# A reservoir, an FFN and an attention in one kernel: startup loads put in another order, the last groups scheduled anew

## Chip, cores and metric

The kernel runs on one core of a Trainium2 chip. The metric is the device time of one execution in microseconds, lower is better. On the core, TensorE (PE) multiplies matrices, VectorE (DVE), ScalarE (ACT) and GpSimd (POOL) work on vectors, and SyncE (SP) issues most DMAs; the engines run side by side and wait for each other by semaphores. A name with an L is a line of the kernel before.

## The reference, cut to what matters

B=32 sequences of T=64 steps with N=512 values run through a recurrence, then a feed-forward layer with ternary weights, an attention within each sequence, and a last product in 8-bit floats.

```python
def derivative(q, p, drive, coupling, bias):          # recurrence, one of 4 stages of RK4
    i_couple = tanh(q) @ coupling.T
    return q - q ** 3 / 3.0 - p + drive + i_couple + bias, EPSILON * (q + ALPHA - BETA * p)
# 64 steps of RK4 from q0 = p0 = cond_2048, drive = x[:, t]; q and p are clipped to +-20 after each
def bitlinear158(x, w):                               # w1: 512 -> 2048, w2: 2048 -> 512
    xn = simple_rmsnorm(x)
    xq = activation_quant(xn)                         # round(xn * 127 / max|xn|) * max|xn| / 127
    return einsum(xq, weight_quant(w))                # round(w / mean|w|) clipped to +-1
x = x + bitlinear158(gelu(bitlinear158(q_trace, w1)), w2)
def attention(x, emb):                                # 16 heads of 32
    scale, shift = split(emb @ W_emb + b_emb)
    q, k, v = (rms_norm(x, g_norm) * (1 + scale) + shift) @ W_qkv
    o = softmax(rms_norm(q, g_q) @ rms_norm(k, g_k).T * 32 ** -0.5) @ v
    return o + o @ W_out
x = x + fp8_linear(attention(x, cond_2048), weight, bias)   # scales are max|.| over the whole tensor
```

## The kernel before

**Staging.** The 64 steps go in 16 groups of 4. A group has 16 slots, one for each RK4 stage of each step. The kernel is a pipeline over groups: in pass n the recurrence of group n runs, beside it the up product and the GELU of group n-1 (`up`), the down product, the residual and the AdaLN of group n-2 (`down`), and the QKV product with the norms of the heads of group n-3 (`att`). A pass has a kind: 0 to 2 fill the pipeline and are unrolled, kind 3 is a loop over n = 3 to 14, kind 15 (`last`) is again unrolled, and kinds 16 (G), 17 (G+1) and 18 (G+2) drain it with no recurrence left: kind 16 has up of group 15, down of 14, att of 13; kind 17 has down of 15 and att of 14; kind 18 has att of 15. After it come 16 pairs of sequences in the attention, and then the fp8 product and the outputs.

**A slot.** The state lies as 128 partitions x 128: partition 32j+b holds columns 128j to 128j+127 of sequence b. In each slot ScalarE takes tanh of the transposed state in two halves (L715), TensorE does 16 coupling products of 32 partitions (L1161, `PS<-W_c,tanhT`; the profile counts float32 products twice, x32), VectorE adds the product to what is ready beforehand (`rest`; or `cubic` alone) and writes the next state (L947) and transposes it in halves (L953), after which tanh can begin again. That circle is serial over all 256 slots. What can be summed ahead of the coupling is: the cubic term (L899), linear terms of older states (`lin`, L866), and their sum `rest` (L917). In the slots of `LINEAR_ON_PE` TensorE adds the linear terms into the same PSUM bank by 4 more products (L1210 to L1224), and VectorE then leaves `rest` out and adds `cubic` alone.

**Between the circles** each engine does its share of up, down and att. TensorE's is in tables by slot (`UP`, `DOWN`, `OLDER`, `NEWER`: parts of the up product, of the down product, and of the QKV product of the older and newer half of a group). Each engine's program is in the order in which it is written here; nothing reorders it.

**Scale factors.** GpSimd makes, for each group and level, the factors of the 8-bit rounding in `scales()` (L428 to L441): six small operations, the last of which are `k[5]` (L439, the factor that is put back after a product) and `k[4]` (L441, the factor that rounds). ScalarE's `round_h` (L619) and `round_q` wait for all six, as does `gelu` (L606), which needs `k[5]`. In the loop `scales()` for `h` runs in slot 13, `round_h(1, 0)` stands in slot 14 ahead of the tanh of slot 15, and the q clip of the group's end follows.

**Startup.** SP loads the state and the coupling matrix `W_c` (4 transfers of 256 KB), then group 1's drive, then `w1`, `wf`, `w2` and the small tensors. ScalarE issues group 0's four drive transfers of 64 KB. GpSimd adds the bias to the drive of step 0 (L422) and then to that of steps 1 to 3 (L424). The ternary weights are made within groups 0 and 1: ScalarE takes magnitudes (L556, 1.9 us each) and signs, VectorE and TensorE sum, in fixed slots.

**The drain.** The last step's state is gathered by four transfers of SP into `q_tok` (L348), rounded, transposed, and taken through up, down, AdaLN (`x2`, transposed by ScalarE into `x2T`), QKV and the norms of the heads; its values go to DRAM by four stores of SP and come back as `v_pair` by four loads (`load_v`, L284), and only then ScalarE loads the table of exp (L723) and the attention begins. `W_out` is loaded on SP ahead of the `x_tok` rows of kind 16.

## Time and profile before

| | |
|---|---|
| median of 3 runs | 821.33 us (818.93 to 822.32) |
| the profiled execution: its own time, its span | 819.43 us, 817.6 us |
| mean granted TensorE clock | 0.998 of full speed |
| TensorE, VectorE, ScalarE, GpSimd busy | 768.3, 675.8, 493.9, 265.2 us |

A row of a timeline reads: start in us from the span's start, duration, engine, line, operation, written tile <- read tiles, shape, and how many instructions follow each other (x2), then in brackets the idle time of that engine just before, and the work that released it. Matmul rows include a pipeline's run-out, so they overlap. Releasers are inferred from semaphores.

### The profile page before, as it was taken

How to read it: one execution, taken by the hardware profiler on the slowest of the kernel's cores; microseconds unless marked ns; L12 is line 12 of the kernel's file. 1: busy time of each engine (PE TensorE's matmuls, PEld its weight loads, DVE VectorE, ACT ScalarE, POOL GpSimd, SP SyncE). 2: the span in 40 equal slices, each digit the busy share in tenths (PEclk: the TensorE clock that was granted, in tenths of full speed). 3: DMA queues.
4: the chain of work that ended last, by engine and by line, in shares of the span. 5: the costliest groups of instructions: out<-in, count | busy, mean ns of one | idle time of the engine just before them, and what ended most of it. 6: DMA issues, size and time to landing. Idle time of an engine off the chain costs nothing.

```text
span 817.6 us, 48005 instructions
## 1 busy us (share of the span) xinstructions
PE 768.3 (94%) x18726; PEld 558.4 (68%) x18726; DVE 675.8 (83%) x2783; ACT 493.9 (60%) x1350; POOL 265.2 (32%) x435
## 2 busy tenths in 40 slices
PE   3879799999999999999999999999998999999986
PEld 2545567777777777777777777777774557888862
DVE  3789899989899999999899999999883247777757
ACT  1688666666676767666776766666775523233225
POOL 2002223354335253354435253444435331000000
PEclk9999999999999999999999999999999999999999
DMA  6953111111111111111111011111113114322105
GB/s 164 353 185 142 32 48 37 26 47 36 44 29 51 27 46 42 31 47 36 45 30 50 24 49 45 28 47 32 35 32 93 43 47 115 87 70 71 50 1 206
DMA packets 57745, 53.56 MB, mean 66 GB/s; under 512 B 10856, under 2 KB 44520, under 8 KB 57064
## 3 DMA queue, kind: packets, MB, share of 16 engines
q1 hardware_dynamic: 56868, 50.63, 20.8%
q8 instruction: 148, 2.42, 1.2%
q10 hardware_dynamic: 708, 0.33, 0.2%
q14 instruction: 21, 0.17, 0.1%
HBM read 34.15 MB, written 12.58 MB: 57 GB/s over the span
## 4 chain that ended last, share of the span: by engine, by line
PE 78%; DVE 8%; DMA 4%; ACT 3%; issue 3%; POOL 2%; SPq 2%; DVEq 0%; ACTq 0%; POOLq 0%
PE PS L1161 70%; DMA big<-in_w_T 3%; PE PS L1307 2%; PE PS L1361 2%; PE PS L1257 2%; DMA arena<-in_x 1%; PE PS L1278 1%; PE PS L1386 1%; ACT wo L556 1%; POOL small L460 1%; DVE small L965 1%; DVE big L1146 1%; DVE z L947 1%; DVE qT L953 1%; DMA x_tok<-in_x 1%
## 5 line engine op out<-in xcount | busy, mean ns | idle before, releaser
L1161 PE MATMUL PS<-W_c,tanhT 128*32 128x128 f32 x8192 | 275.2, 274 | 10.1 <-ACT tanhT L715 8.4
L1161 PEld LDWEIGHTS PS<-W_c,tanhT 128*32 128x32 f32 x8192 | 221.0, 110 | 41.9 <-ACT tanhT L715 35.4
L1161 PE MATMUL PS<-W_x,arena 128*32 128x256 f32 (+1 forms) x3088 | 210.6, 381 | 1.4 <-ACT arena L638 1.4
L715 ACT ACTIVATE tanhT<-qT 128x64 f32<-128x64 f32 x510 | 102.2, 247 | 160.2 <-DVE qT L953 158.7
L1161 PEld LDWEIGHTS PS<-W_x,arena 128*32 128x32 f32 (+1 forms) x3088 | 97.9, 110 | 43.4 <-issue 2.2
L460 POOL TENSOR_TENSOR small<-small,minus_half 128x16 f32<-128x16 f32 x32 | 95.2, 2975 | 3.6 <-POOL small L456 2.0
L953 DVE STREAM_TRANSPOSE qT<-z 128x64 f32<-128x64 f32 x384 | 69.7, 219 | 0.0
L1161 PE MATMUL PS<-wo,r1T 128*32 128x512 bf16 x1024 | 67.3, 379 | 0.7 <-issue 0.4
L1161 PE MATMUL PS<-wo,arena 128*32 128x512 bf16 x1024 | 67.0, 379 | 0.0
L899 DVE SCALAR_TENSOR_TENSOR cubic<-sq,z 128x128 f32<-128x128 f32 x192 | 54.6, 284 | 14.8 <-ACT sq L549 14.7
L1161 PE MATMUL PS<-wo,W_c 128*128 128x256 f32 x256 | 62.3, 389 | 0.0
L549 ACT ACTIVATE sq<-z 128x128 f32<-128x128 f32 x192 | 56.4, 294 | 0.0
L619 ACT ACTIVATE arena<-arena,round_c,small 128x512 f32<-128x512 f32 x64 | 49.9, 805 | 9.1 <-POOL small L441 9.1
L947 DVE SCALAR_TENSOR_TENSOR z<-PS,cubic 128x64 f32<-128x64 f32 x216 | 38.4, 219 | 18.0 <-PE PS L1161 15.8
L1161 PEld LDWEIGHTS PS<-wo,W_c 128*128 128x128 f32 x256 | 46.3, 190 | 6.8
L490 POOL TENSOR_TENSOR p_b<-p_a,z 128x128 f32<-128x128 f32 x48 | 21.9, 457 | 85.5 <-PE PS L1161 38.4
L606 ACT ACTIVATE arena<-PS,small 128x512 f32<-128x512 f32 x64 | 43.3, 677 | 7.5 <-PE PS L1161 6.8
L432 POOL TENSOR_SCALAR small<-small 128x1 f32<-128x1 f32 x32 | 9.0, 280 | 113.2 <-DVE small L973 84.9
L1161 PEld LDWEIGHTS PS<-wo,r1T 128*32 128x32 bf16 x1024 | 30.1, 97 | 22.1 <-issue 2.4
L965 DVE TENSOR_REDUCE small<-arena 128x1 f32<-128x512 f32 x64 | 43.3, 677 | 1.6 <-ACT arena L606 1.6
L723 ACT ACTIVATE W_x<-W_x 128x1024 f32<-128x1024 f32 x16 | 16.9, 1057 | 45.6 <-DVE W_x L1065 45.6
L1161 PE MATMUL PS<-lin,ident 128*32 128x128 f32 x752 | 39.2, 275 | 5.3 <-DVE z L947 5.0
(151 smaller groups left out, 1393.2 us busy)
## 6 DMA issues: line engine op xcount, KB each, us to landing
big<-in_w_T SPq DMA_DIRECT2D x2, 4096.0 KB, 18.1
q_tok<-q_ring SPq DMA_DIRECT2D x256, 16.0 KB, 1.8
x_tok<-in_x SPq DMA_DIRECT2D x64, 64.0 KB, 2.0
x_dram<-x SPq DMA_DIRECT2D x64, 64.0 KB, 1.7
v_dram<-v_tok SPq DMA_DIRECT2D x64, 64.0 KB, 1.7
W_x<-v_dram SPq DMA_DIRECT2D x64, 64.0 KB, 2.5
big<-x_dram SPq DMA_DIRECT2D x16, 256.0 KB
out_y<-big SPq DMA_DIRECT2D x16, 256.0 KB, 2.0
```

What stands on the lines that cost most here:

```text
L460: nc.gpsimd.tensor_tensor(rms_qk[:, hs], var_qk[:, hs], minus_half[:, :], ALU.pow).then_inc(S["qk_rms"], 1)
L490: nc.gpsimd.tensor_tensor(p_b[:, :], p_a[:, :], z[2][:, :], ALU.add).then_inc(S["p_b_ready"], 1)
L549: nc.scalar.activation(sq[:, :], cur, ACT.Square, scale=SQUARE[stage]).then_inc(S["square_ready"], 1)
L606: nc.scalar.activation(h[:, N * c:N * c + N], ps_up[c % 2], ACT.Gelu, scale=k_q[5]).then_inc(S["gelu_done"], 1)
L619: nc.scalar.activation(hc, hc, ACT.Identity, scale=k_h[4], bias=round_c[:, :]).then_inc(S["h_rounded"], 1)
L715: nc.scalar.activation(tanhT[:, half(i)], qT[:, half(i)], ACT.Tanh, scale=(IN_SCALE[1:] + [1.0])[stage]).then_inc(S["tanh_ready"], 1)
L723: nc.scalar.activation(expo[m], expo[m], ACT.Exp).then_inc(S["exp_ready"], 1)
L899: nc.vector.scalar_tensor_tensor(out=cubic[:, :], in0=sq[:, :], scalar=LIFT[stage], in1=cur, op0=ALU.subtract, op1=ALU.mult).then_inc(S["c ...
L947: nc.vector.scalar_tensor_tensor(out=new[:, half(i)], in0=ic[:, half(i)], scalar=OUT_SCALE[stage], in1=to[:, half(i)], op0=ALU.mult, op1=s ...
L953: nc.vector.transpose(qT[:, half(i)], new[:, half(i)]).then_inc(S["qT_ready"], 1)
L965: nc.vector.tensor_reduce(mx_h[:, c:c + 1], h[:, N * c:N * c + N], AX, ALU.max, apply_absolute_value=True).then_inc(S["h_absmax"], 1)
L1161: return nc.tensor.matmul(o, a, b, start=start, stop=stop)
```

## The change

**Startup.** ScalarE issues one transfer (step 0 of group 0, 64 KB) instead of four of 64 KB each; SP waits until `W_c` has landed and then issues steps 1 to 3 of group 0, `w1`, `wf`, and only then group 1's drive. GpSimd adds the bias to step 0 on its arrival, and that of steps 1 to 3 after slot 0. **Weight preparation.** ScalarE's magnitudes go from slots 6 to 9 and 12 to 15 to slots 7 to 10 and 13 to 16, what depends on them a slot later; the last weight's quantisation (4 operations of VectorE) goes from slots 28 to 31 to kind 17. **The slots.** Slot 2 leaves `LINEAR_ON_PE`, so VectorE sums `rest` there and TensorE does 4 products fewer, in 14 groups. `scales()` makes `k[4]` before `k[5]`; the roundings wait for five operations, GELU and the residual for six. **The drain.** The last gather is split between SP and ScalarE, the stores and the first loads of the values too, where ScalarE waits for all stores and then issues two loads before its table of exp. `x2T` of the last group has a home of its own (in `drive`), VectorE rounds parts 1 and 3 of the last `h` and copies one half of `hT`; the tables of kinds 16 to 18 are new, with all 16 down parts of the last group in one slot; `W_out` is loaded later on SP; two products that kept TensorE busy in kind 18 are gone.

On VectorE, slot 2 of a looped group: `lin4b` and `lin` are linear sums, `cubic` the cube term, L947 and L992 the write of the next state. Before:

```order
L953 STREAM_TRANSPOSE qT<-z 128x64
L216 REGISTER_ALU
L953 STREAM_TRANSPOSE qT<-z 128x64
L866 SCALAR_TENSOR_TENSOR lin4b<-z,lin4a 128x128
L216 REGISTER_ALU
L899 SCALAR_TENSOR_TENSOR cubic<-sq,z 128x128
L866 SCALAR_TENSOR_TENSOR lin<-z,lin4b 128x128
L871 TENSOR_TENSOR p_c<-p_b,z 128x128
L947 SCALAR_TENSOR_TENSOR z<-PS,cubic 128x64 x2
```

After (its lines are those of the changed kernel, here and below):

```order
L998 STREAM_TRANSPOSE qT<-z 128x64
L218 REGISTER_ALU
L998 STREAM_TRANSPOSE qT<-z 128x64
L911 SCALAR_TENSOR_TENSOR lin4b<-z,lin4a 128x128
L218 REGISTER_ALU
L944 SCALAR_TENSOR_TENSOR cubic<-sq,z 128x128
L962 SCALAR_TENSOR_TENSOR rest<-lin,cubic 128x128
L911 SCALAR_TENSOR_TENSOR lin<-z,lin4b 128x128
L916 TENSOR_TENSOR p_c<-p_b,z 128x128
L218 REGISTER_ALU
L992 SCALAR_TENSOR_TENSOR z<-PS,rest 128x64 x2
```

The sum `rest` now stands between `cubic` and the write, which reads `rest`.

On GpSimd, the factors of `h` in slot 13 of a looped group; `small` holds them, the last two rows of 128x1 are `k[5]` and `k[4]` before, `k[4]` and `k[5]` after. Before:

```order
L432 TENSOR_SCALAR small<-small 128x1
L434 TENSOR_TENSOR small<-small,minus_half 128x1
L436 TENSOR_SCALAR small<-small 128x1
L438 TENSOR_TENSOR small<-small,minus_one 128x1
L439 TENSOR_SCALAR small<-small 128x1
L441 TENSOR_SCALAR small<-small 128x1
L492 TENSOR_TENSOR p_c<-p_b,z 128x128
```

After:

```order
L456 TENSOR_SCALAR small<-small 128x1
L458 TENSOR_TENSOR small<-small,minus_half 128x1
L460 TENSOR_SCALAR small<-small 128x1
L462 TENSOR_TENSOR small<-small,minus_one 128x1
L464 TENSOR_SCALAR small<-small 128x1
L465 TENSOR_SCALAR small<-small 128x1
L218 REGISTER_ALU x3
L516 TENSOR_TENSOR p_c<-p_b,z 128x128
```

The rows look alike, and only the meaning of the last two differs: L464 now writes `k[4]`, L465 `k[5]`.

On TensorE, from the transposes of the last group's rounded `h` into its down product; `ident_h,arena` are transposes, `W_x,arena` the QKV product of older groups, `wo` the down product. Before:

```order
L1257 MATMUL PS<-ident_h,arena 32x128 x32
L1161 MATMUL PS<-W_x,arena 32x256 x8
L1257 MATMUL PS<-ident_h,arena 32x128 x32
L1161 MATMUL PS<-W_x,arena 32x256 x12
L1161 MATMUL PS<-wo,arena 32x512 x32
L1161 MATMUL PS<-W_x,arena 32x256 x4
L1161 MATMUL PS<-wo,arena 32x512 x16
L1161 MATMUL PS<-W_x,arena 32x256 x4
L1161 MATMUL PS<-wo,arena 32x512 x16
L1232 MATMUL PS<-ident_h,arena 32x128 x16
L1161 MATMUL PS<-W_x,arena 32x256 x4
L1161 MATMUL PS<-wo,r1T 32x512 x32
```

After:

```order
L1229 MATMUL PS<-W_x,arena 32x256 x8
L1335 MATMUL PS<-ident_h,arena 32x128 x32
L1229 MATMUL PS<-W_x,arena 32x256 x12
L1229 MATMUL PS<-wo,arena 32x512 x32
L1229 MATMUL PS<-W_x,arena 32x256 x12
L1229 MATMUL PS<-wo,arena 32x512 x16
L1229 MATMUL PS<-W_x,arena 32x256 x12
L1229 MATMUL PS<-wo,arena 32x512 x16
L1306 MATMUL PS<-ident_h,arena 32x128 x16
L1229 MATMUL PS<-W_x,arena 32x256 x12
L1229 MATMUL PS<-wo,r1T 32x512 x64
```

The QKV products of the group before move ahead of the last transposes, and nothing but transposes stands around the down product of the last group, which is one row of 64 instead of pieces among QKV products.

The diff, cut to its core:

```diff
+        x2T_last = drive[:, :, :].rearrange("p t n -> p (t n)").rearrange("p (c t) -> p c t", c=KC)
...
-        LINEAR_ON_PE = (2, 3, 4, 5, 6, 7, 8, 12)
+        LINEAR_ON_PE = (3, 4, 5, 6, 7, 8, 12)
...
+        def store_v(eng, n, t):
+            eng.dma_start(v_dram[:, bass.ds(n * TS + (t - 3 * TS), 1), :].rearrange("b t d -> (b t) d"),
+                          v_tok[B * t:B * t + B, :]).then_inc(S["v_stored"], 16)
+
+        def gather_last(eng, columns):
+            for j in columns:
+                eng.dma_start(q_tok[B * (TS - 1):B * TS, NJ * j:NJ * j + NJ],
+                              q_ring[B * j:B * j + B, TS - 1, :]).then_inc(S["q_gathered"], 16)
...
-            load_drive(1)
+
+            sp.wait_ge(S["ld_coupling"], 16 * J)
+            for j in range(J):
+                sp.dma_start(drive_raw[B * j:B * j + B, 1:TS, :], x[:, 1:TS, NJ * j:NJ * j + NJ]
+                             ).then_inc(S["drive_loaded"], 16)
             sp.dma_start(w1_raw.rearrange("p (c n) -> p c n", c=KC),
...
+            load_drive(1)
...
-                if kind == G:
-                    wait(sp, "ic_ready", G * SLOTS)
-                    sp.dma_start(W_o[:, :, :], W_out.rearrange("(c p) n -> p c n", p=P)).then_inc(S["ld_wout"], 16)
...
-                if rec:
+
+                    for t in range(2 if kind == G + 2 else TS):
+                        store_v(sp, n, t)
+                if rec and not last:
                     gather(TS - 1)
+                if last:
+
+                    hold(sp, ("q_clipped", step_of(n, TS)))
+                    gather_last(sp, (0, 1))
+                if kind == G:
+                    wait(sp, "ic_ready", G * SLOTS)
+                    sp.dma_start(W_o[:, :, :], W_out.rearrange("(c p) n -> p c n", p=P)).then_inc(S["ld_wout"], 16)
...
-            for m in range(2):
-                load_v(sp, m, m)
+            load_v(sp, 0, 0, (0,))
+            load_v(sp, 1, 1)
...
-            pool.wait_ge(S["drive_loaded"], 16 * J)
+            pool.wait_ge(S["ld_drive"], 16)
             nc.gpsimd.tensor_tensor(drive[:, 0, :], drive_raw[:, 0, :], bias_N[:, :], ALU.add
                                     ).then_inc(S["first_drive"], 1)
-            nc.gpsimd.tensor_tensor(drive[:, 1:TS, :], drive_raw[:, 1:TS, :],
-                                    bias_N[:, :].unsqueeze(1).broadcast_to([P, TS - 1, NJ]), ALU.add
-                                    ).then_inc(S["drive_ready"], 1)
+
+            def rest_of_first_drives():
+                pool.wait_ge(S["drive_loaded"], 16 * J)
+                pool.wait_ge(S["ic_ready"], 1)
+                nc.gpsimd.tensor_tensor(drive[:, 1:TS, :], drive_raw[:, 1:TS, :],
+                                        bias_N[:, :].unsqueeze(1).broadcast_to([P, TS - 1, NJ]), ALU.add
+                                        ).then_inc(S["drive_ready"], 1)
...
-                nc.gpsimd.tensor_scalar(k[5], k[2], 1.0 / 127, mean, ALU.mult, ALU.mult).then_inc(S[name], 1)
                 hold(pool, (name, base + 4))
                 nc.gpsimd.tensor_scalar(k[4], k[3], 127.0, k[1], ALU.mult, ALU.mult).then_inc(S[name], 1)
+                nc.gpsimd.tensor_scalar(k[5], k[2], 1.0 / 127, mean, ALU.mult, ALU.mult).then_inc(S[name], 1)
...
+                    if kind == 0 and s == 0:
+                        rest_of_first_drives()
...
-            for j in range(J):
-                act.dma_start(drive_raw[B * j:B * j + B, :, :], x[:, 0:TS, NJ * j:NJ * j + NJ]
-                              ).then_inc(S["drive_loaded"], 16)
+            act.dma_start(drive_raw[:, 0, :], x[:, 0, :].rearrange("b (j n) -> j b n", j=J)
+                          ).then_inc(S["ld_drive"], 16)
...
-                if 6 <= s < 6 + SUMS:
-                    magnitudes(0, s - 6)
-                if 12 <= s < 12 + SUMS:
-                    if s == 12:
+                if 7 <= s < 7 + SUMS:
+                    magnitudes(0, s - 7)
+                if 13 <= s < 13 + SUMS:
+                    if s == 13:
...
-                    magnitudes(1, s - 12)
+                    magnitudes(1, s - 13)
...
-                    wait(act, "h_scale", at(n, level, 6, 6))
+                    wait(act, "h_scale", at(n, level, 6, 5))
...
+                    if kind == G + 1:
+                        wait(act, "dp_4_ready", G * TS)
+                    else:
...
+                    nc.scalar.activation((x2T_last if kind == G + 1 else x2T)[:, :, :], ps_T4.rearrange("p (c t) -> p c t", c=KC), ACT.Copy
...
-                    if att and s == 0:
+                    if att and s == (2 if kind == G + 1 else 0):
                         square_qk(0)
-                    if att and s == 4:
+                    if att and s == (8 if kind == G + 1 else 4):
                         square_qk(1)
+                    if kind == G + 2 and s == 5:
+
+                        keep_qkT(1, n - 1)
+                        keep_v(n - 1)
                     if att and s == 11:
                         keep_qkT(0)
-                    if att and s == 13:
+                    if att and s == (15 if kind == G + 2 else 13) and kind != G + 1:
                         keep_v()
-                    if att and s == 14:
+                    if att and s == 14 and kind != G + 1:
                         keep_qkT(1)
 
-                    if down and s == 0:
+                    if down and s == 0 and kind != G + 1:
                         round_h(2, 3)
                     if down and s == 1:
                         keep_hT(0)
-                    if down and s == 3:
+                    if down and s == 3 and kind != G + 1:
...
-                        round_h(1, 1)
+                        if kind != G:
+                            round_h(1, 1)
                         round_h(1, 2)
...
+                if last:
+                    wait(act, "q_rounded", at(n, 1, 1, 1))
+                    wait(act, "q_absmax", at(n, 1, 1, 1))
+                    wait(act, "q_clipped", step_of(n, TS))
+                    gather_last(act, (2, 3))
...
+            act.wait_ge(S["v_ready"], G)
+            for t in range(2, TS):
+                store_v(act, G + 2, t)
+            act.wait_ge(S["v_stored"], 16 * TS * G)
+            load_v(act, 0, 0, (1,))
...
-                if 28 <= s < 28 + KC:
-                    if s == 28:
-                        dve.wait_ge(S["wf_step"], KC + 4)
-                    nc.vector.tensor_scalar(wf_q[:, s - 28, :], wf_raw[:, s - 28, :], wf_scale, None, ALU.mult,
-                                            saturate=False).then_inc(S["wf_step"], 1)
...
+                def round_last_h(c):
+
+                    wait(dve, "h_scale", at(n, 1, 6, 5))
+                    hc = h[:, N * c:N * c + N]
+                    nc.vector.tensor_scalar(hc, hc, k_h[4], ROUND_LOW, ALU.mult, ALU.add).then_inc(S["h_rounded_dve"], 1)
+
+                def keep_last_hT():
+                    wait(dve, "hT_ps", at(n, 2, 2, 2))
+                    wait(dve, "down_ready", at(n, 2, 1, 0))
+                    nc.vector.tensor_scalar(hT[:, FC // 2:FC, :], ps_T4h.rearrange("p (c t) -> p c t", c=FC // 2),
+                                            -LIFT16, None, ALU.add).then_inc(S["hT1_ready"], 1)
...
+                    if kind == G + 1 and 2 <= s < KC + 2:
+
+                        quantise_last_weight(s - 2)
+                    if kind == G and s == 13:
+                        head_norm(1)
                     if up and s == 13:
                         total_h()
+                    if kind == G and s == 14:
+                        round_last_h(1)
+                        round_last_h(3)
+                    if kind == G + 1 and s == 0:
+                        keep_last_hT()
 
                     if att and s == 1:
                         head_sums(0)
-                    if att and s == 4:
+                    if att and s == (8 if kind == G + 1 else 4):
                         head_norm(0)
-                    if att and s == 5:
+                    if att and s == {G + 1: 10, G + 2: 3}.get(kind, 5):
...
+            OLDER = {G: {0: (10, 12), 1: (12, 15), 3: (15, 18), 4: (18, 21), 5: (21, 24)},
+                     G + 1: {0: (10, 12), 6: (12, 16), 12: (16, 18), 15: (18, 24)},
+                     G + 2: {11: (16, 20), 14: (20, 24)}}
+            NEWER = {G + 1: {13: (0, 8), 14: (8, 16)}}
+            DOWN_LAST = {1: (0, FC)}
...
+                    if kind == G and s == 12:
+                        transpose_qk(1)
+                    if kind == G and s == 15:
+                        transpose_h(1, 0)
+                    if kind == G + 1 and s == 11:
                         transpose_qk(0)
```

## Rows read from the trace of the kernel before

**Rows 1.** The page: busy time of the engines (part 1), granted TensorE clock by slice (part 2).
```profile
PE 768.3 (94%) x18726; PEld 558.4 (68%) x18726; DVE 675.8 (83%) x2783; ACT 493.9 (60%) x1350; POOL 265.2 (32%) x435
...
PEclk9999999999999999999999999999999999999999
```

**Rows 2.** Timeline of the start: us, duration, engine, line, operation, tiles [idle before <-releaser].
```profile
11.44 0.45 POOL L422 TENSOR_TENSOR arena<-arena,bias_N 128x128 f32<-128x128 f32 x1 [7.31 <-DMA arena<-in_x]
12.01 1.19 DVE L770 SCALAR_TENSOR_TENSOR v<-p_st,arena 128x128 f32<-128x128 f32 x2 [6.42 <-POOL arena L422]
...
13.54 1.96 PE L1161 MATMUL PS<-W_c,tanhT 128*32 128x128 f32 x32
```

**Rows 3.** The tile W_c in the first 16 us: its four transfers.
```profile
DMA to landing us min/median/max: 4.7/6.1/7.9
```

**Rows 4.** Timeline of ScalarE in the first two groups.
```profile
29.15 1.91 ACT L556 ACTIVATE wo<-big 128x2048 bf16<-128x2048 f32 x1 [1.14 <-DMA big<-in_w_T]
...
49.30 0.38 ACT L715 ACTIVATE tanhT<-qT 128x64 f32<-128x64 f32 x2
...
52.72 0.39 ACT L715 ACTIVATE tanhT<-qT 128x64 f32<-128x64 f32 x2
...
58.20 0.40 ACT L715 ACTIVATE tanhT<-qT 128x64 f32<-128x64 f32 x2 [0.43 <-DVE qT L953]
...
60.70 0.40 ACT L715 ACTIVATE tanhT<-qT 128x64 f32<-128x64 f32 x2 [0.86 <-DVE qT L953]
```

**Rows 5.** Timeline of ScalarE at the end of the second group.
```profile
94.81 0.81 ACT L619 ACTIVATE arena<-arena,round_c,small 128x512 f32<-128x512 f32 x1 [2.13 <-POOL small L441]
```

**Rows 6.** Timeline around the last slots of two groups in the loop.
```profile
316.90 0.35 DVE L947 SCALAR_TENSOR_TENSOR q_raw<-PS,rest 128x64 f32<-128x64 f32 x2
...
350.12 0.64 POOL L439 TENSOR_SCALAR small<-small 128x1 f32<-128x1 f32 x1
...
350.85 0.51 POOL L441 TENSOR_SCALAR small<-small 128x1 f32<-128x1 f32 x1
350.93 1.48 PE L1161 MATMUL PS<-W_x,arena 128*32 128x256 f32 x24
...
351.40 0.82 ACT L619 ACTIVATE arena<-arena,round_c,small 128x512 f32<-128x512 f32 x1 [0.48 <-POOL small L441]
...
352.74 0.29 DVE L899 SCALAR_TENSOR_TENSOR cubic<-sq,z 128x128 f32<-128x128 f32 x1 [0.42 <-ACT sq L549]
...
353.75 0.35 DVE L947 SCALAR_TENSOR_TENSOR q_raw<-PS,rest 128x64 f32<-128x64 f32 x2
```

**Rows 7.** Timeline of TensorE and VectorE in slots 2 and 10 of that group.
```profile
322.26 0.39 PE L1161 MATMUL PS<-lin,ident 128*32 128x128 f32 x8
...
322.48 1.05 PE L1161 MATMUL PS<-W_c,tanhT 128*32 128x128 f32 x32
...
322.58 0.29 DVE L899 SCALAR_TENSOR_TENSOR cubic<-sq,z 128x128 f32<-128x128 f32 x1 [0.37 <-ACT sq L549]
...
323.67 0.36 DVE L947 SCALAR_TENSOR_TENSOR z<-PS,cubic 128x64 f32<-128x64 f32 x2 [0.40 <-PE PS L1161]
...
341.07 0.28 DVE L899 SCALAR_TENSOR_TENSOR cubic<-sq,z 128x128 f32<-128x128 f32 x1
341.45 0.29 DVE L917 SCALAR_TENSOR_TENSOR rest<-lin,cubic 128x128 f32<-128x128 f32 x1
```

**Rows 8.** Timeline of the drain and the start of the attention.
```profile
612.21 2.85 SPq L348 DMA_DIRECT2D q_tok<-q_ring  x4
...
644.09 0.75 DVE L979 SCALAR_TENSOR_TENSOR x<-PS,small,x_tok 128x512 f32<-128x512 f32 x1 [0.82 <-PE PS L1161]
...
665.09 1.28 ACT L723 ACT_TABLE_LOAD   x1
...
665.22 0.91 PE L1161 MATMUL PS<-big 32*64 32x64 f32 x64 [0.87 <-ACT big L657]
...
668.68 1.06 ACT L723 ACTIVATE W_x<-W_x 128x1024 f32<-128x1024 f32 x1 [2.31 <-DVE W_x L1065]
```

105 lines of the change are left out of this document (59 added, 46 removed).

## The prediction, made before the changed kernel had run

> **What bounds the kernel now.** I read the page's busy times first: TensorE is busy 94% of the span, VectorE 83%, with the clock at full speed in every slice [rows 1]. That alone would say "take products off TensorE". But the recurrence is a circle of tanh, coupling, state, transpose over 256 slots, and TensorE's other products only fill its gaps, so I then read, by timelines, which wait ends last in the stretches that the change touches: the startup, a few slots of the first groups, two slots of a looped group, and the drain. A looped group takes 36.85 us (353.75 less 316.90, the same write one group apart) [rows 6]; there are 14 like it, so 0.3 us in a group is worth 4 us. Times of the trace are in the profiled execution's own scale (819.43 us); the median of the shown runs lies 1.9 above it. I sum against 819.43.
>
> **Startup: -3.7 us.** TensorE's first coupling row starts at 13.54. Before it, the chain is drive landed, GpSimd bias at 11.44, VectorE's first sum at 12.01, which takes 1.19 us because GpSimd's second bias addition, for steps 1 to 3, runs beside it [rows 2]; and `W_c` lands 7.9 us after issue for the slowest of its four transfers [rows 3], at about 11.1. So both inputs arrive together, and drive was the later. The change takes 192 KB of group 0's drive and, till `W_c` has landed, also group 1's drive (256 KB) out of the way of 1 MB of `W_c` and 64 KB of drive. Of the roughly 1.5 MB that shared the link until 11.1, at least 448 KB are gone and `w1` (1 MB) can't start beside it. Taking the 7.9 us as all bandwidth gives 7.9 x 0.7 = 5.5; as 2 us of fixed latency (an estimate: the shortest transfer of the four took 4.7) with the rest in proportion to bytes it is 6.1. I take `W_c` landed at 9.3. The small transfer lands well before; the GpSimd addition (0.45) and VectorE's sum at half the price (0.5, an estimate: one operation of that shape takes 0.29 [rows 7], two follow) are done before 9.4. TensorE starts at about 9.8 against 13.5. Bounds: -2.9 if each transfer keeps the mean latency of 6.1 after a later issue, -4.8 if the first lands as fast as the shortest, 4.7 [rows 3]. Here a rule bears on it: VectorE's 1.19 us beside a GpSimd operation fits the Trainium skill, "SBUF — State Buffer", section "SBUF: two separate sides": the two engines' shared ports are an exclusive lock, for a whole instruction.
>
> **Groups 0 and 1: -1.25 us.** Slots 7 to 10 in place of 6 to 9: ScalarE waits 1.14 for `w1` and takes 1.91 for a magnitude right before a tanh of the circle [rows 4]; a slot later `w1` has arrived (its issue moves back by less than the gain), which saves about 1.1 of waiting, and 0.4 more for the slot that no longer carries the wait in its tail: -1.5. The magnitudes themselves aren't hidden: a slot that carries one and a sign takes 3.42 (52.72 less 49.30), one with neither 2.50 (60.70 less 58.20) [rows 4]. The shift of 13 to 16 makes slot 16 such a one: +0.9. The bias addition of steps 1 to 3 now stands in slot 1 beside VectorE, which I price as the excess seen at 12.01, at half: +0.3; smaller shifts cancel (-0.2, +0.2, +0.15). At slots 28 to 31 `wf` is no longer quantised, four operations of VectorE of 0.5 us each that push the sums from which GpSimd makes the factors; ScalarE waits 2.13 for these at 94.81 [rows 5], half of it gone: -1.1. Range -2.5 to +0.5, where slot 16 and the new wait on `w1` decide.
>
> **Looped groups: k[4] first, -3.9 us.** GpSimd makes `k[5]` at 350.12 (0.64) and `k[4]` at 350.85 (0.51); ScalarE's rounding starts at 351.40, after an idle 0.48 that ended with `k[4]` [rows 6]. Behind it on ScalarE stand the tanh of the last slot and the square that VectorE's `cubic` waits for, 0.42 till 352.74 [rows 6]; from there VectorE works without a wait (`cubic`, `p_st`, `rest`, two sums for the next step) to the write at 353.75. With `k[4]` first it is there 0.4 to 0.5 earlier; the rounding can start at 351.0, and tanh and square move by about 0.35. What is late next is VectorE's own work before `cubic`, and TensorE: 24 QKV products from 350.93, 1.48 with their run-out [rows 6], so TensorE is free at 352.2 at the earliest and the coupling can be 0.2 earlier; the rest of the gain comes out of slack, for the write at 353.75 shows no wait for TensorE. I take the write at 353.45: -0.30 in 13 groups (2 to 14), -3.9. Bounds: 0, if TensorE was the true holder; -0.45 x 13 = -5.9. In group 15 TensorE is behind: 0. No cost on the other side: `k[5]` is later by 0.5, and its readers (GELU, residual) stand many slots later.
>
> **Looped groups: slot 2, -0.5 us.** TensorE loses 4 products (x8 in the trace's count), which hold it for 0.22 (322.48 less 322.26) [rows 7]. But VectorE then needs one operation more between `cubic` at 322.58 and the write at 323.67, before which it waited 0.40 for TensorE [rows 7]. Slot 10 shows the form after the change: `cubic` at 341.07, `rest` at 341.45, 0.38 later [rows 7]. 322.58 plus 0.29, 0.38 for `rest`, and two more 0.3 operations that already stand there puts the write at 323.6 to 323.7, where it was. I take -0.05 a group, and +0.1 in group 2: -0.5. Together the looped groups give -4.4, from -6.0 to 0.
>
> **Drain: -1.5 us.** From the last gather at 612.21 [rows 8] on there is no circle, and the chain is up, GELU, factors, down, x1, AdaLN, QKV, norms, values. I drew it up anew, row by row, with the durations of the trace:
> - ScalarE issues two of the gather's transfers, so it squares the older group's q and k later; the transposes that wait for them put TensorE 1.3 us back. Up starts 2.0 later than its 622.05.
> - TensorE's up row then runs without QKV parts between, and two engines round `h` (0.8 a part): the last rounding comes no later than before, down ends near 641.4, the residual starts at 641.6 against 644.09 [rows 8]: -2.5. Its `x_tok` rows, now behind `W_out` on the link, land at 641.3 by my estimate, a tie.
> - QKV in one piece, and then the powers on GpSimd for the heads' norms, unchanged; the logits start at 661.5 against 665.22: -3.7.
> - But exp waits for ScalarE, which now stores two value rows, waits until all four have landed (about 2.3 us after `v` is ready at 662.3), issues two loads, and only then loads the table, 1.28 us [rows 8]. exp starts at 667.15 against 668.68: -1.5.
>
> Moved across queues: `W_out` goes from before kind 16's `x_tok` to behind it, ahead of kind 17's. It is wanted in the attention only. Bounds of the drain: -3.5 if exp follows the logits as now (3.46 later), +1 if the waiting ScalarE costs a further store round trip. The two-queue parts have a rule against them: the Trainium skill, "DMA: Bandwidth & Descriptors", section "Issuing engines are not separate DMA queues", says that transfers started by different engines share the same 16 DMA engines and that only sequencer time is saved. By it the split saves SP's issue time alone: SP's issue of four gathers takes 2.85 us [rows 8], so half of that, 1.4, which my schedule already has. The attention and the end are unchanged: 0.
>
> Sum: -3.7 - 1.25 - 4.4 - 1.5 = -10.85; 819.43 becomes 808.6, a profiled execution's time. I say 809.0, since the shown runs lie from 0.5 below to 2.9 above it.
>
> **Rivals.**
> - *TensorE is the bound after all*: busy 94% [rows 1] speaks for it. Then `k[4]` brings nothing, but slot 2's products bring their 0.22 in each of 14 groups, -3.1 in place of -4.4: 809.9. Against it: `cubic` waits for ScalarE in slot 2 (0.37) and slot 15 (0.42), and the write of slot 15 then shows no wait for TensorE [rows 6, 7]. Chance 0.10.
> - *`k[4]` isn't on the path* and slot 2 brings nothing: the looped group stays 36.85, -4.4 becomes 0: 813.0. For it: 24 products lie beside it, and end as tanh does. Chance 0.17.
> - *Startup short*: `W_c`'s time is latency, each transfer takes its 6.1 whatever runs beside it; or the drive's one transfer over 128 partitions is slow. Then -1.0 in place of -3.7: 811.5. Chance 0.12.
> - *The drain loses*: ScalarE's wait for the stores puts exp at 670, +1: 811.3. Chance 0.10.
> - *Slower*: TensorE's clock. It is at full speed in all slices [rows 1], and the change makes two holes in TensorE's work, about 2 us at the end of the up product and 2 us before exp, where two products that kept it busy are gone. If the granted clock falls from the 2.4 GHz level to 1.2 in one of these, each us of TensorE work until it rises costs one more; it turns the result from 10.85 us of such work on. With both holes caught and 12 us of work after them, 820.5. Against it: idle stretches of 2.31 us at 668.68 on ScalarE's side [rows 8] went by without a fall. The Trainium skill, "TensorE: Matmul & The Clock Gate", Part 1, says that idle time throttles the array to 1.2 GHz; no row here shows a fall. Chance 0.03.
> - *Slot 2 costs*: VectorE is the later one there by the added `rest` (0.29 [rows 7]) in 14 groups, +4.1 in place of -0.5: 813.2. Chance 0.05.
>
> **How the numbers follow.** Forecast 0.43, rivals as given. Predicted 809.0. Its own bounds reach to about 804 (startup -4.8, loop -6.0, drain -2.5) and upward the single failures to 813; two at once give 815 or more. Range 803.5 to 815.0, leaving out some 0.15. A measurement can tell from no change what differs by over 0.5%, 4.1 us, so faster means below 817.2: 0.92. Within it 0.05, slower 0.03.
>
> **What would show it.** TensorE's first coupling row at 9 to 10.5, not 13.5. ScalarE's wait before the rounding near 0 and a looped group of 36.5. Slot 2's write released by VectorE's own chain. Residual of the last group about 2.5 earlier relative to the last clip, logits 3.7, exp 1.5. Wrong, if a looped group stays at 36.85, if `W_c` lands after 10.5, or if exp comes later than 56.5 us after the last gather's issue.

## The result, and the profile after

The changed kernel takes 816.1 us (median of 7 runs, 812.25 to 818.79) against 819.19 us of the kernel before beside it (7 runs, 817.28 to 822.32). The ratio is 0.9947, with a 95% interval of 0.9923 to 0.9970: faster by 0.5%, some 4.3 us (the ratio compares runs made beside each other; the two medians differ by 3.1). Forecast were 809.0 us, with a range of 803.5 to 815.0. The direction was right; the size was less than half, and the time lies outside the range.

The profiled execution has a span of 816.6 us against 817.6. In the page of the changed kernel, its busy times and its clock by slices hardly differ from those of [rows 1]:

```profile
PE 767.6 (94%) x18610; PEld 560.0 (69%) x18610; DVE 679.6 (83%) x2800; ACT 491.4 (60%) x1347; POOL 258.3 (32%) x435
...
PEclk9999999999999999999999999999999999999999
```

The digits of the clock hide what the mean says, 0.990 against 0.998. So I set the two timelines side by side at fixed marks. The last write of q is the second half of slot 255 (of two writes in a row the timeline prints the start of the first, 0.14 us sooner); exp(a) is ScalarE's exp of pair a.

| mark, us from the span's start | before | after | difference |
|---|---|---|---|
| slot 0 written | 15.77 | 14.73 | -1.04 |
| end of group 1 | 97.24 | 97.12 | -0.12 |
| last write of q | 611.65 | 607.24 | -4.41 |
| exp(0) | 668.68 | 667.13 | -1.55 |
| exp(3) | 686.19 | 686.99 | +0.80 |
| exp(15) | 775.20 | 774.22 | -0.98 |
| end | 817.6 | 816.6 | -1.0 |

Groups 2 to 15 bring 4.3 us. From the last write of q to exp(3) 5.2 us are lost, and 1.8 come back by exp(15), where the execution before was slower than the others (89.0 us from exp(3) to exp(15), the other twelve profiles 86.9 to 88.7).

**Start.** Timeline of the changed kernel, answering to [rows 2] and, with the tile's transfers, to [rows 3]:

```profile
10.55 0.45 POOL L442 TENSOR_TENSOR arena<-arena,bias_N 128x128 f32<-128x128 f32 x1 [3.40 <-DMA arena<-in_x]
11.12 0.49 DVE L816 SCALAR_TENSOR_TENSOR v<-p_st,arena 128x128 f32<-128x128 f32 x2 [3.75 <-POOL arena L442]
...
12.10 0.65 PE L1229 MATMUL PS<-v,ident 128*32 128x128 f32 x8 [12.10 <-DMA W_c<-in_coupling_T]
...
15.77 1.10 DVE L944 SCALAR_TENSOR_TENSOR cubic<-sq,z 128x128 f32<-128x128 f32 x1 [0.17 <-ACT sq L574]
```

```profile
DMA to landing us min/median/max: 4.4/5.6/9.0
```

VectorE's sum takes 0.49 in place of 1.19, as expected, and TensorE is now released by `W_c` itself. But `W_c` came no sooner: 9.0 us for the slowest transfer against 7.9. The 1.10 us of `cubic` in slot 1 stand beside GpSimd's moved addition (15.72 to 16.72).

Two views of the kernel before, and one of the changed kernel, tell more of `W_c`. Group 1's drive in the kernel before:

```profile
12.96 1.74 SPq L312 DMA_DIRECT2D arena<-in_x  x4
```

So SP issued it only after `W_c` had landed, for `load_drive` waits until GpSimd has worked on group 0's drive; `w1`, behind it, went at 14.73. Neither ever ran beside `W_c`. What the change took away from beside it is 192 KB, not 448. The DMA engines from 8 to 11 us, before and after (columns: stretch, length, busy us and count of PE, PEld, DVE, ACT, POOL, then granted clock, DMA share, GB/s):

```profile
8.00:11.00 3.00, 0.00 (x0) 0.00 (x0) 0.00 (x0) 0.00 (x0) 0.00 (x0) 1.00 0.48 86
...
8.00:11.00 3.00, 0.00 (x0) 0.00 (x0) 0.00 (x0) 0.00 (x0) 0.45 (x1) 1.00 0.27 68
```

From 4 to 8 us their share was 1.12 before and 0.94 after. In the last 3 us they had little to do in the changed kernel, and `W_c` was still not there: other transfers' bytes did not hold it then. What did is not shown.

**A looped group**, answering to [rows 6] and [rows 7]:

```profile
314.91 0.35 DVE L992 SCALAR_TENSOR_TENSOR q_raw<-PS,rest 128x64 f32<-128x64 f32 x2
...
320.59 0.29 DVE L944 SCALAR_TENSOR_TENSOR cubic<-sq,z 128x128 f32<-128x128 f32 x1 [0.36 <-ACT sq L574]
320.99 0.29 DVE L962 SCALAR_TENSOR_TENSOR rest<-lin,cubic 128x128 f32<-128x128 f32 x1
...
321.60 0.34 DVE L992 SCALAR_TENSOR_TENSOR z<-PS,rest 128x64 f32<-128x64 f32 x2
...
348.82 0.80 ACT L645 ACTIVATE arena<-arena,round_c,small 128x512 f32<-128x512 f32 x1
...
350.35 0.29 DVE L944 SCALAR_TENSOR_TENSOR cubic<-sq,z 128x128 f32<-128x128 f32 x1
...
351.36 0.35 DVE L992 SCALAR_TENSOR_TENSOR q_raw<-PS,rest 128x64 f32<-128x64 f32 x2
```

A group takes 36.45 us instead of 36.85. The rounding's row has lost its wait of 0.48, and `cubic` of the last slot its 0.42. In slot 2 the write comes 1.01 after `cubic` (321.60 less 320.59), where it came 1.09 after it, and no longer waits for TensorE.

**The drain and the first pairs**, from the timeline of the changed kernel, answering to [rows 8]:

```profile
607.80 1.58 SPq L301 DMA_DIRECT2D q_tok<-q_ring  x2
607.82 1.56 ACTq L301 DMA_DIRECT2D q_tok<-q_ring  x2
...
609.81 0.60 ACT L674 ACTIVATE arena<-PS 128x512 f32<-128x512 f32 x1 [2.33 <-issue]
...
611.16 0.63 PE L1335 MATMUL PS<-ident_h,arena 128*32 128x128 f16 x32 [2.03 <-ACT arena L645]
611.62 2.55 PE L1229 MATMUL PS<-W_x,arena 128*32 128x256 f32 x24
...
639.77 0.75 DVE L1037 SCALAR_TENSOR_TENSOR x<-PS,small,x_tok 128x512 f32<-128x512 f32 x1 [1.07 <-DMA x_tok<-in_x]
...
660.26 0.60 ACT L679 ACTIVATE v_tok<-PS 128x512 f32<-128x512 f32 x1 [1.21 <-PE PS L1229]
660.89 2.06 ACTq L296 DMA_DIRECT2D v_dram<-v_tok  x2
...
664.26 1.55 ACTq L290 DMA_DIRECT2D W_x<-v_dram  x2
665.84 1.28 ACT L763 ACT_TABLE_LOAD   x1 [4.98 <-issue]
667.13 1.06 ACT L763 ACTIVATE W_x<-W_x 128x1024 f32<-128x1024 f32 x1
...
668.24 1.10 PE L1449 MATMUL PS<-ident,W_x 128*128 128x128 f32 x8 [3.58 <-ACT W_x L763]
```

ScalarE issues two gather transfers and only then does the older group's copy; behind it TensorE stands for 2.03 us, and the 24 QKV products that follow take 2.55 us instead of 1.48. At the other end ScalarE spends 4.98 us on stores, a wait and loads before the table of exp, and TensorE stands for 3.58 us. Busy times by stretch of the changed kernel (columns as above) show what happened to the clock behind each idle stretch:

```profile
35.00:38.00 3.00, 0.45 (x10) 0.38 (x12) 1.76 (x8) 3.00 (x7) 0.46 (x1) 1.00 1.05 401
38.00:42.00 4.00, 4.00 (x81) 3.26 (x74) 1.69 (x8) 0.75 (x5) 0.46 (x1) 0.57 1.06 390
609.00:611.00 2.00, 0.13 (x4) 0.00 (x0) 0.51 (x1) 1.19 (x2) 0.00 (x0) 1.00 0.25 65
611.00:616.00 5.00, 4.84 (x84) 2.48 (x88) 1.46 (x3) 2.72 (x5) 4.14 (x5) 0.66 0.16 44
...
665.00:668.00 3.00, 0.00 (x0) 0.00 (x0) 0.00 (x0) 2.15 (x2) 0.45 (x1) 1.00 0.46 130
...
669.50:677.00 7.50, 7.50 (x140) 5.13 (x126) 3.93 (x6) 1.74 (x3) 1.23 (x2) 0.54 0.39 106
```

Three times TensorE idles and then works at the 1.2 GHz level for some 4 to 7 us; before, no stretch up to 812 us did. The first of them, at 35 us, has another origin: a pause of TensorE that nothing in the profile ends.

```profile
37.62 0.42 PE L1229 MATMUL PS<-W_c,ident 128*32 128x256 f32 x3 [2.55 <-issue]
```

### The profile page after: what moved, and what is told of

It is laid out like the page before. It is cut to its first block and busy times, and to the rows that moved or that the text cites. A ratio compares the mean times of both kernels' runs of the same rounds, so it can differ in the third digit from the quotient of the medians.

```text
span 816.6 us, 47805 instructions
## 1 busy us (share of the span) xinstructions
PE 767.6 (94%) x18610; PEld 560.0 (69%) x18610; DVE 679.6 (83%) x2800; ACT 491.4 (60%) x1347; POOL 258.3 (32%) x435
## 5 line engine op out<-in xcount | busy, mean ns | idle before, releaser
L1229 PEld LDWEIGHTS PS<-W_c,tanhT 128*32 128x32 f32 x8192 | 223.6, 110 | 39.0 <-ACT tanhT L750 33.6
L645 ACT ACTIVATE arena<-arena,round_c,small 128x512 f32<-128x512 f32 x62 | 48.2, 802 | 3.5 <-POOL small L464 3.5
L992 DVE SCALAR_TENSOR_TENSOR z<-PS,cubic 128x64 f32<-128x64 f32 x188 | 33.2, 218 | 15.4 <-PE PS L1229 12.8
L516 POOL TENSOR_TENSOR p_c<-p_b,z 128x128 f32<-128x128 f32 x48 | 21.9, 457 | 72.1 <-DVE lin L911 44.7
```

Of the source, the lines that this page charges most:

```text
L516: nc.gpsimd.tensor_tensor(p_c[:, :], p_b[:, :], z[3][:, :], ALU.add).then_inc(S["p_c_ready"], 1)
L645: nc.scalar.activation(hc, hc, ACT.Identity, scale=k_h[4], bias=round_c[:, :]).then_inc(S["h_rounded"], 1)
L992: nc.vector.scalar_tensor_tensor(out=new[:, half(i)], in0=ic[:, half(i)], scalar=OUT_SCALE[stage], in1=to[:, half(i)], op0=ALU.mult, op1=s ...
L1229: return nc.tensor.matmul(o, a, b, start=start, stop=stop)
```

## Experiments

Theory A: the looped groups gave what was forecast, and the new drain gives it back, by ScalarE's part in the transfers and by the clock. Theory B: the new order of the products is at fault, or the gain went in the first groups. The kernels e1 to e4 ran on one chip beside each other, e5 to e8 on another, e9 to e11 on a third, with the kernel before at 820.82, 820.32 and 821.31 us. The table gathers all of them; times and distances in its last four columns are in us of each one's profiled execution, which need not be typical: that of e9 was the fastest of its twelve (813.96 us), that of the changed kernel the second slowest of its seven.

| kernel | median us | ratio to before (95%) | end of group 1 | last write of q | to exp(0) | to exp(3) |
|---|---|---|---|---|---|---|
| before | 819.19 | 1 | 97.24 | 611.65 | 57.04 | 74.54 |
| changed | 816.1 | 0.9947 (0.9923, 0.9970) | 97.12 | 607.24 | 59.90 | 79.76 |
| e1 old drain | 815.36 | 0.9930 (0.9911, 0.9949) | 100.03 | 609.49 | 56.55 | 74.00 |
| e2 values on SP | 817.66 | 0.9957 (0.9937, 0.9977) | 96.69 | 606.81 | 57.88 | 80.79 |
| e3 gather on SP | 815.27 | 0.9942 (0.9920, 0.9964) | 95.42 | 605.86 | 57.31 | 74.80 |
| e4 both on SP | 815.16 | 0.9930 (0.9912, 0.9948) | 98.82 | 609.64 | 53.66 | 77.21 |
| e5 k[4] first | 814.98 | 0.9943 (0.9917, 0.9969) | 97.66 | 608.17 | 57.54 | 75.17 |
| e6 slot 2 | 818.15 | 0.9985 (0.9964, 1.0005) | 101.46 | 614.22 | 56.89 | 74.42 |
| e7 startup | 819.05 | 1.0000 (0.9977, 1.0022) | 96.15 | 610.64 | 57.53 | 75.01 |
| e8 mixed | 813.07 | 0.9918 (0.9894, 0.9941) | 96.06 | 606.11 | 52.89 | 72.31 |
| e9 changed again | 818.62 | 0.9966 (0.9946, 0.9987) | 95.10 | 605.43 | 58.36 | 76.57 |
| e10 changed, kept busy | 816.57 | 0.9932 (0.9911, 0.9952) | 97.13 | 607.50 | 60.66 | 78.31 |
| e11 mixed again | 812.48 | 0.9899 (0.9870, 0.9927) | 94.05 | 604.25 | 54.28 | 73.78 |

### The two edits of the looped groups, each alone

e5, on the kernel before:

```diff
-                nc.gpsimd.tensor_scalar(k[5], k[2], 1.0 / 127, mean, ALU.mult, ALU.mult).then_inc(S[name], 1)
                 hold(pool, (name, base + 4))
                 nc.gpsimd.tensor_scalar(k[4], k[3], 127.0, k[1], ALU.mult, ALU.mult).then_inc(S[name], 1)
+                nc.gpsimd.tensor_scalar(k[5], k[2], 1.0 / 127, mean, ALU.mult, ALU.mult).then_inc(S[name], 1)
...
-                    wait(act, "h_scale", at(n, level, 6, 6))
+                    wait(act, "h_scale", at(n, level, 6, 5))
```

> The kernel before with k[4] ahead of k[5] alone. Theory A (k[4] is on the path of the last slot of each looped group): a looped group takes 36.55 us in place of 36.85, the last write of q 3.5 to 4.5 us earlier than before where no stall of the first two groups differs, ScalarE's idle before the first rounding 0.1 or less. Theory B (TensorE or VectorE holds the slot): 36.85 stays. Also a second look at the old startup and first two groups: by theory C (the new startup makes TensorE stall in groups 0 and 1 and its clock fall) this one has no granted clock below 0.97 before 100 us.

Two writes of q a group apart, in its timeline:

```profile
315.69 0.35 DVE L948 SCALAR_TENSOR_TENSOR q_raw<-PS,rest 128x64 f32<-128x64 f32 x2
...
352.23 0.34 DVE L948 SCALAR_TENSOR_TENSOR q_raw<-PS,rest 128x64 f32<-128x64 f32 x2
```

36.54 in place of 36.85: -0.31, forecast -0.30. From the end of group 1 to the last write it brings 3.9 us (510.5 against 514.4), forecast 3.9. Theory B falls here. Its ratio, 0.9943, is already that of the whole changed kernel.

e6, on the kernel before: `LINEAR_ON_PE = (3, 4, 5, 6, 7, 8, 12)`.

> The kernel before with slot 2 off TensorE alone. Theory A: VectorE's added sum takes the place of TensorE's wait, a looped group changes by -0.05 to -0.15 us. Theory B (the rival of the prediction, TensorE's products bound slot 2): 0.22 less in each, 36.63. Again the old startup: no clock below 0.97 before 100 us by theory C.

```profile
320.53 0.34 DVE L947 SCALAR_TENSOR_TENSOR q_raw<-PS,rest 128x64 f32<-128x64 f32 x2
...
326.60 0.29 DVE L917 SCALAR_TENSOR_TENSOR rest<-lin,cubic 128x128 f32<-128x128 f32 x1
...
327.21 0.35 DVE L947 SCALAR_TENSOR_TENSOR z<-PS,rest 128x64 f32<-128x64 f32 x2
...
357.28 0.35 DVE L947 SCALAR_TENSOR_TENSOR q_raw<-PS,rest 128x64 f32<-128x64 f32 x2
```

36.75: -0.10, between the forecast of -0.05 and the rival's -0.22, and nearer to the first. The write now follows VectorE's own `rest` by 0.6 and names no wait. The time, 0.9985, can't be told from no change. The two gains add up in a looped group: -0.31 and -0.10, and the changed kernel has -0.40. From the end of group 1 to the last write e6 brings 1.65 us, for group 15 gains 0.36 too. Both edits with the old drain (e1) bring 4.95, the changed kernel 4.3: its group 15, with the new tables, takes 36.81 us against 36.57 in e1, and two of its looped groups are longer by 0.16 and 0.28; what makes them so isn't shown.

But this kernel, with the old startup, also has pauses with no releaser in its first groups and a clock of 0.5 at 33 to 36 and at 91 to 94 us: what I called theory C in the expectations, that the new startup brings these, falls. That it makes them more frequent isn't excluded.

### The startup alone

e7, on the kernel before: the startup transfers and GpSimd's first additions as changed, nothing else.

> The kernel before with the new startup transfers alone (weight preparation in its old slots). Prediction's working: first coupling product at 9 to 10.5 and 3.7 us won. Theory A from the changed kernel's trace: W_c still lands at about 10.5 to 12, first product at 11.9 to 12.5, 1.0 to 1.6 us won at slot 0. By theory C there is a stall of TensorE of over 1.4 us that nothing in the profile ends between 28 and 50 us, or a granted clock of 0.5 before 100 us, and the gain is gone by slot 31.

```profile
8.43 0.45 POOL L426 TENSOR_TENSOR arena<-arena,bias_N 128x128 f32<-128x128 f32 x1 [4.34 <-DMA arena<-in_x]
9.00 0.49 DVE L779 SCALAR_TENSOR_TENSOR v<-p_st,arena 128x128 f32<-128x128 f32 x2 [3.15 <-POOL arena L426]
...
11.40 0.66 PE L1170 MATMUL PS<-v,ident 128*32 128x128 f32 x8 [11.40 <-DMA W_c<-in_coupling_T]
```

Here the small drive transfer is early by 3.0 us, and `W_c` decides alone: its slowest transfer takes 8.0 us. TensorE starts 1.74 us sooner than before (first row at 11.40 against 13.14), and in slot 1 the moved addition takes 0.9 of it back (slot 0's write to slot 1's: 2.98 us against 2.07); group 1 ends 1.1 sooner. The ratio is 1.0000, with an interval of 0.9977 to 1.0022, which is too wide to see 1 us. Over all profiles, the slowest transfer of `W_c` takes 8.0 to 9.0 us in ten with the new startup and 7.9 to 8.2 in the three with the old one (before, e5, e6); TensorE's first row is at 11.40 to 12.10 against 13.14 to 13.48. Taking 192 KB out of its way made `W_c` not a bit faster.

What comes after it scatters more than it brings. In six of the thirteen profiles TensorE has one or two pauses of 1.8 to 2.7 us near 29 to 40 us that end by nothing the profile shows (changed, e1, e4, e6, e8, e10; five of ten with the new startup, one of three with the old). Where there are none, group 1 ends at 94.05 to 96.69 with the new and at 97.24 and 97.66 with the old startup: some 2 us won, with the weight preparation a slot later in all of the new ones but e7. Where there are, it ends at 96.06 to 101.46.

### The drain undone

e1: the kernel before with the new startup, weight preparation, `k[4]` first and slot 2; its drain, values and last weight's quantisation are the old ones.

> The kernel before, with the new startup, the weight preparation one slot later, k[4] first and slot 2 off TensorE, but with the old drain, the old value transfers and the old place of the last weight's quantisation. Theory A (the looped groups gave their 4.4 us, and the new drain gives 3.4 of it back): 4 to 5 us under the kernel before, ratio about 0.995, the last write of q about 4.4 earlier and exp(0) 57.2 us behind it, as before; no stretch of the drain with a granted clock of 0.5. Theory B (the new drain is neutral and the rest of the gain was lost in the first two groups): no faster than the changed kernel, ratio about 0.9947 or above.

0.9930, at least as good as the changed kernel, although its first two groups went badly (group 1 ends at 100.03). Exp(3) comes 74.0 us after the last write of q, against 79.8. No clock of 0.5 stands in the drain. So the new drain as a whole brings nothing. Why is read below from single executions: by their times, e1 to e4 and the changed kernel can't be told apart, since the intervals of all five overlap.

### ScalarE's part in the transfers

e3, on the changed kernel:

```diff
-                    gather_last(sp, (0, 1))
+                    gather_last(sp, (0, 1, 2, 3))
...
-                if last:
-                    wait(act, "q_rounded", at(n, 1, 1, 1))
-                    wait(act, "q_absmax", at(n, 1, 1, 1))
-                    wait(act, "q_clipped", step_of(n, TS))
-                    gather_last(act, (2, 3))
```

> The changed kernel with the last gather wholly on SP; ScalarE goes straight to the older group's copy. Theory A (two issues on ScalarE make TensorE idle for 2 us in the drain, the clock falls to 0.5 for nearly 4 us and the up product starts late): ScalarE's 2.3 us hole behind the last tanh's group goes, TensorE's idle stretch of 2 us at 609 goes or halves, no 0.5 clock there, up starts 12 to 13 us after the last write of q instead of 15. The gather itself lands 0.8 later. Exp(0) moves by less, 0.5 to 1.5. Theory B (the order of the products in the new tables makes up late): up still starts 14 to 15 us after the last write of q.

```profile
606.01 0.58 ACT L674 ACTIVATE arena<-PS 128x512 f32<-128x512 f32 x1
...
606.42 2.85 SPq L301 DMA_DIRECT2D q_tok<-q_ring  x4
...
610.51 0.63 ACT L612 ACTIVATE junk_q<-q_tok 128x512 bf16<-128x512 f32 x1 [1.15 <-DMA q_tok<-q_ring]
...
616.88 3.74 PE L1224 MATMUL PS<-wo,r1T 128*32 128x512 bf16 x64
```

The copy follows the last write by 0.15 us instead of 2.57, TensorE's idle 2 us are gone, and up starts 11.0 us after the last write of q in place of 14.9. The last residual comes at +29.8 (changed: +32.5; before: +32.4). Exp(0) came 2.6 sooner (57.3), more than the 0.5 to 1.5 expected, and no sooner than in the kernel before (57.0); the ratio, 0.9942, is that of the changed kernel. Split over two queues the gather had landed by +3.85 (VectorE's maximum of it at 611.09), in one queue at +4.65: 0.8 us won on the transfer.

What was lost behind it has to be freed of the clock, which also fell in e3, elsewhere: it was 0.50 at 625 to 628 us there, at 629 to 632 in e4, at 624 to 626 in e11. Us after the last write of q:

| kernel | gather | up starts | down starts | last residual | clock of 0.5 up to there |
|---|---|---|---|---|---|
| before | SP | 10.4 | 27.9 | 32.4 | none |
| changed | split | 14.9 | 28.4 | 32.5 | before up |
| e2 | split | 15.2 | 28.6 | 34.1 | before up |
| e9 | split | 13.1 | 26.6 | 31.2 | none |
| e10 | split | 13.1 | 26.6 | 31.9 | none |
| e3, e4, e11 | SP | 11.0 | 26.2 | 29.8 | between up and down |
| e8 | SP | 11.0 | 24.5 | 28.7 | none |

So the issues on ScalarE cost 2.1 us, a fall before up 1.8, one between up and down 1.7. This agrees with the Trainium skill, "DMA: Bandwidth & Descriptors", section "Issuing engines are not separate DMA queues": what is saved is a sequencer's issue time, and here it was another sequencer that paid it. The new order of the products costs 0.6 at up (11.0 against 10.4) and more than pays it back by the residual, so theory B's first half falls. In changed, e2, e8, e9 and e10 the residual also waits for its `x_tok` rows.

e2, on the changed kernel: all stores and loads of the values on SP, none on ScalarE.

> The changed kernel with all value stores and value loads on SP again; ScalarE has no transfer between its last copy and the table of exp. Theory A (ScalarE's queue of two stores, a wait and two loads holds exp by 3.5 us, and the idle TensorE lets its clock fall): table load right behind the last copy, exp(0) about 2.5 to 3.5 earlier after the last write of q (56.5 to 57.5 in place of 60.0), TensorE's idle stretch before the transposes of exp shorter than 3.6 us, granted clock 1.00 from 668 to 680, time 2 to 5 us under the changed kernel. Theory B (exp waits for something else, as the logits): exp(0) stays at 60.

Exp(0) came 2.0 sooner, 57.9, where 2.5 to 3.5 were expected, and the time is no better: 817.66 us, 0.9957. The first weighted sum came no sooner: it now waited for the values.

```profile
670.43 0.61 POOL L548 COPY q_tok<-W_x 128x512 f32<-128x512 f32 x1 [12.77 <-DMA W_x<-v_dram]
```

The values need 9.1 us from ScalarE's copy (661.36) to GpSimd's (670.43), against 7.3 by two queues (660.26 to 667.55). TensorE idles for 3.45 us all the same, now before the weighted sum, and the clock falls there: exp(3) is 22.9 behind exp(0). Theory A had the place of ScalarE's hold right, but what it hides is a second chain of the same length.

e4, both on SP.

> The changed kernel with both on SP: the last gather and all value transfers. Theory A: the sum of the two, 3 to 6 us under the changed kernel (about 811), and at least as good as the old drain; exp(0) 56 us or less after the last write of q. Theory B (one of the two is hidden by the other): no better than the better single one.

Exp(0) at 53.7, within the expected 56, exp(3) at 77.2: again a 3.71 us hole before the weighted sum, and a clock of 0.5 from 669 to 677. The time is 815.16 us, 0.9930, not the 811 that I expected, and by their intervals no better than e3 alone: theory B.

### The clock

e9 is the changed kernel once more, e10 differs from it by one number: `keep_clock(7)` instead of `keep_clock(4)` behind the first logits, so TensorE has three more unused products in the hole before the transposes of exp.

> The changed kernel itself once more, as the neighbour of the next two, and for a second look at where its clock falls. Theory A (the idle stretch of 2.0 us at 4 us after the last write of q, and that of 3.6 us before the transposes of exp, bring the clock down nearly always): granted clock 0.5 at both places again, exp(0) 59 to 60 us after the last write of q, exp(3) near 20 after exp(0). Theory B (it was that execution's chance): at most one of them shows again. About 816 us.

> The changed kernel with seven products instead of four that keep TensorE busy between the first logits and the transposes of exp (their results aren't used). Theory A (the clock alone makes the first pairs longer): idle 0.8 us or less there, clock 1.00 from 668 to 680, exp(3) 17.5 us behind exp(0) in place of 19.9, exp(0) itself still near 59.9, 2.0 to 2.4 us under the changed kernel. Theory B (the pairs wait for the values): exp(3) still at 19 or more.

e9, behind its two idle stretches of 1.89 and 3.41 us:

```profile
609.00:614.00 5.00, 4.79 (x116) 2.77 (x119) 1.52 (x3) 3.38 (x6) 4.09 (x5) 1.00 0.17 46
661.00:664.50 3.50, 0.48 (x2) 0.00 (x0) 0.00 (x0) 2.00 (x2) 0.25 (x1) 1.00 0.35 101
664.50:669.00 4.50, 4.10 (x132) 3.66 (x136) 1.98 (x3) 0.94 (x2) 0.97 (x2) 0.62 0.35 94
```

e10, over the same place:

```profile
664.00:668.00 4.00, 4.00 (x11) 1.71 (x9) 0.83 (x1) 1.13 (x1) 0.00 (x0) 1.00 0.35 96
668.00:678.00 10.00, 8.62 (x278) 6.26 (x276) 5.42 (x8) 4.06 (x6) 1.83 (x3) 1.00 0.37 106
```

With the hole filled the clock stays up, and exp(3) is 17.65 us behind exp(0), as in the kernel before (17.50), against 19.86 and 18.21 in the two executions of the changed kernel. The medians are 816.57 and 818.62, the ratios 0.9932 and 0.9966 with intervals that just overlap. One profile alone would prove little, for e3 has a hole of 3.68 us at the same place, no fall, and 17.48 us from exp(0) to exp(3). In e9 the first fall, at 611 us, did not come, and only one of the two showed again, as theory B had it; "nearly always" was wrong. Counted over the profiles of the new drain, an idle TensorE of 3.4 to 3.7 us was followed by the fall in four of five cases (changed, e2, e4, e9; not e3), one of 1.9 to 2.3 us in three of six, one of 1.6 us in three of eight. In all 13 profiles, the old drain's too, TensorE also idles for 1.43 to 1.45 us, ending between 85.6 and 91.2 us; in four of them (e1, e3, e4, e6) the clock fell to 0.50 there. The Trainium skill, "TensorE: Matmul & The Clock Gate", Part 1, says that an idle array is throttled to 1.2 GHz, and that the point at which the clock changes moves from run to run. The rows agree with the first, as the level is 0.50 of full speed each time; that the same hole is followed by a fall in one execution and not in another fits the second. It may be part of why the changed kernel scatters over 6.5 us; that isn't shown, and the kernel before scatters over 5.0 beside it.

### A version that beats both

e8 and e11 are the same kernel: the changed one, with

```diff
-                    gather_last(sp, (0, 1))
+                    gather_last(sp, (0, 1, 2, 3))
...
-            load_v(sp, 0, 0, (0,))
+            load_v(sp, 0, 0)
...
             for t in range(2, TS):
                 store_v(act, G + 2, t)
-            act.wait_ge(S["v_stored"], 16 * TS * G)
-            load_v(act, 0, 0, (1,))
...
+                    if a == 0:
+                        wait(pe, "PT_ready", 2)
+                        keep_clock(3)
                     weighted(a)
```

> The changed kernel with the last gather on SP, ScalarE storing two value rows but waiting for none and loading none, all loads on SP, and three added products (not needed for the result) that keep TensorE busy before the first weighted sum. Theory A: exp(0) 53.5 to 54 us after the last write of q as with both on SP, first weighted sum at 59 to 59.7 in place of 60.3 to 63, no granted clock of 0.5 from 665 to 680; 2 to 4 us under the changed kernel. Theory B (values, or TensorE's order, hold the attention whatever the queues do): first weighted sum at 60.3 or later, and the time that of the kernel with the gather alone on SP.

> The kernel with the last gather on SP, ScalarE storing two value rows, all loads on SP and three added products, again, to have its ratio to the kernel before and to the changed kernel beside it in more rounds. Theory A: 2 to 4 us under the changed kernel, near 813; the last write of q to exp(3) 72 to 73 us.

ScalarE still issues two stores, which hold its table load by 2.06 us, but it waits for none to land. In the timeline of e11:

```profile
655.21 2.00 ACTq L296 DMA_DIRECT2D v_dram<-v_tok  x2
...
657.25 1.28 ACT L758 ACT_TABLE_LOAD   x1 [2.06 <-issue]
```

```profile
660.00:676.00 16.00, 15.43 (x368) 10.49 (x367) 9.39 (x14) 5.10 (x7) 2.45 (x4) 1.00 0.40 109
```

The clock stays at 1.00 from 660 to 676, exp(3) comes 72.3 and 73.8 us after the last write of q (before 74.5, changed 79.8; 72 to 73 were expected). Ratios 0.9918 and 0.9899; e11 took 812.48 us against 818.62 of the changed kernel (e9) and 821.31 of the one before beside it, and its interval, 0.9870 to 0.9927, lies apart from that of e9. The 6 us are more than the 2 to 4 that I forecast for it; that its execution had no pauses in the first groups (94.05) doesn't explain a median, and how they divide between the single edits isn't settled. Nor is it shown that this drain beats the old one: the interval of e1, which has the other edits and the old drain (0.9911 to 0.9949), overlaps with it.

## Why the prediction was right or wrong

- **What bounds the kernel**, and the looped groups: right in mechanism, and in the sum partly by luck. Forecast -4.4 us, measured -4.3 from group 2 to the last write. `k[4]` alone brought the forecast 3.9. Slot 2 alone brought 1.65 where 0.5 was forecast: -0.10 a group instead of -0.05, and 0.36 in group 15, which the sum didn't have. What the changed kernel lost again, in group 15 and in two looped groups, hid this. The step "what is late next is VectorE's own work" holds; TensorE, busy 94%, was not the bound.
- **Startup, -3.7**: the failing term is "`W_c` landed at 9.3". It scaled the 7.9 us by bytes of which "at least 448 KB are gone". 256 of these were never there, since group 1's drive was issued at 12.96 in the kernel before too; and with the other 192 gone the transfer still took 8.0 to 9.0, in the end beside DMA engines that were little busy. Right was that the drive's chain leaves the path and that VectorE's sum costs 0.49. That is worth 1.0 to 2.1 at the first product. My own rival "startup short" named the size (-1.0) at a chance of 0.12; whether latency is the reason, as it says, no run shows.
- **Groups 0 and 1, -1.25**: measured +0.9 from slot 0 to the end of group 1 in the profile shown; in the four profiles with the new startup and weight preparation and no pause it is -1.8 to +0.7 (79.7 to 82.2 us for that stretch, 81.5 before). Pauses of TensorE with no releaser are larger than the term, and their cause is open. One term was too small: the moved addition, priced at +0.3, costs 0.9, as slot 1 takes 2.99 us instead of 2.07.
- **Drain, -1.5**, measured +2.9 at exp(0). First, "the transposes that wait for them put TensorE 1.3 us back" and "Up starts 2.0 later": it started 4.5 later. The new tables cost 0.6 of this (11.0 in e3 against 10.4), ScalarE's issues 2.1, the fall of the clock behind the hole 1.8, which the term didn't have. Second, "a tie" for the `x_tok` rows behind `W_out`: the residual waited for them in five of eight profiles, 1.07 us in the changed kernel, up to 2.36 in e2. By both, "residual 2.5 earlier" was not reached (32.5 against 32.4), nor "logits 3.7" (52.9 against 53.6, so 0.7). Without ScalarE's gather the residual did come 2.6 earlier and the logits 3.4 (50.2, e3), in spite of a fall there. Third, the chain at ScalarE: stores landed 3.4 us after the copy instead of 2.3, and loads took 1.55, so exp was 6.3 us behind the value copy, not 4.85. The first of these could have been read before, for in the old kernel, too, SP's loads come 3.1 us after the end of the copy:

```profile
661.14 0.60 ACT L649 ACTIVATE v_tok<-PS 128x512 f32<-128x512 f32 x1
...
664.85 10.20 SPq L288 DMA_DIRECT2D W_x<-v_dram  x12
```

- **The attention, 0**: measured +2.4 to exp(3). This is the rival *Slower*, whose mechanism and both places were named, with a chance of 0.03; the falls came at both, but over some 4 and 7 us of work, of which the path felt 1.8 and 2.4. In e9 the second was shorter and cost 0.6. Its being unlikely rested on an idle stretch of ScalarE, which says nothing about TensorE: TensorE had no pause above 1.2 us in the old drain.
- **Range**: it ended at 815.0, as two failures at once were to be left out; startup, drain and clock failed together, and the last two are one mechanism, an idle TensorE.

## What to carry to other kernels

A transfer moved to a second queue saves issue time on one sequencer and spends it on the other; look at what stands behind it there, and beware of letting an engine on the path wait for a landing. Removing a wait can show a next chain of equal length, so write down both chains to the join (here exp and values) before choosing. Every hole that a new order leaves in TensorE should be priced twice, once as idle and once as slow work behind it, and can be filled with unused products. When two profiles are compared, look first where the clock fell in each: by the start of the down products e3 leads e9 by 0.4 us, and without its own fall it would by 2.1. And before bytes are taken out of a transfer's way, look when they are issued.

## What the runs showed that I had not expected

- The slowest of four transfers of 256 KB took 8.0 to 9.0 us from issue to landing without, and 7.9 to 8.2 with, 192 KB more beside them.
- TensorE's clock fell at holes as short as 1.4 us, but not each time: four of 13 at 1.4, three of eight at 1.6, four of five at 3.4 to 3.7.
- TensorE can pause for 1.8 to 2.7 us with nothing in the profile to end it, while the DMA engines are nearly always fully busy (share 0.7 to 1.06); but they are as busy at 32 to 42 us in the profiles without a pause. It stands in half of the profiles, with the old startup too. What it waits for wasn't tried.
